# The first row tile's keys made inside the last block's epilogue, in a four-layer graph network

## The diff under test

The first row tile (r = 0) leaves the loop of tiles. Blocks 0 to 3 of its keys are made in banks 3 to 6 right after `spread_d` of the last block and ahead of its `squares`; blocks 4 to 6 in banks 3 to 5 after `squares`, once the first four are copied; block 7 in bank 6 once the last block's z and squares are there. ScalarE copies them in three parts (4, 3 and 1 banks): the first between the last block's z bias and its halved squares. The scalar loop over the blocks is cut by one and the last block written out. The staging of the first two z tiles moves ahead with it. The first two key buffers change places, and the counts of `key_mm` and `key_ok` shift by one.

```diff
--- before.py
+++ after.py
@@ -148,7 +148,7 @@
 
         zT = Q[:, 0:4096]
         sq_parts = Q[:, 4096:6144].bitcast(BF16)
-        keys = [Q[:, 6144:10240], Q[:, 10240:14336], Gb_flat, f2_bc[:, :]]
+        keys = [Q[:, 10240:14336], Q[:, 6144:10240], Gb_flat, f2_bc[:, :]]
         ones = Q[:, 14336:14464]
         pick = Q[:, 14464:14528].bitcast(BF16)
         z_st = [Q[:, 14528:14656], Q[:, 14656:14784]]
@@ -621,25 +621,35 @@
                 stream(b, 3, Gb, slot, landed(0),
                        {1: lambda: spread_d(b - 1), 4: lambda: squares(b - 1)})
             spread_d(NB - 1)
+
+            def key_block(b, u, j):
+                nc.tensor.matmul(bank(b), z_st[u], zT[:, j * BW:(j + 1) * BW], start=True, stop=False)
+                return nc.tensor.matmul(bank(b), pick, sq_parts[:, j * BW:(j + 1) * BW], start=False, stop=True)
+
+            pe.wait_ge(zst_ok, 1)
+            pe.wait_ge(z_ok, NB - 1)
+            pe.wait_ge(sp_ok, NB - 1)
+            for j in range(4):
+                mm = key_block(3 + j, 0, j)
+            mm.then_inc(key_mm, 1)
             squares(NB - 1)
-
-
+            pe.wait_ge(key_ok, 1)
+            for j in range(4, NB - 1):
+                mm = key_block(j - 1, 0, j)
+            mm.then_inc(key_mm, 1)
             pe.wait_ge(z_ok, NB)
             pe.wait_ge(sp_ok, NB)
             pe.wait_ge(sqc_ok, NB)
+            key_block(NB - 2, 0, NB - 1).then_inc(key_mm, 1)
 
             def keys_of(r, u):
                 pe.wait_ge(zst_ok, r + 1)
                 for h in range(2):
-                    if not (isinstance(r, int) and r == 0):
-                        pe.wait_ge(key_ok, 2 * r + (h - 1))
+                    pe.wait_ge(key_ok, 2 * r + h)
                     for j in range(4 * h, 4 * h + 4):
-                        nc.tensor.matmul(bank(j), z_st[u], zT[:, j * BW:(j + 1) * BW], start=True, stop=False)
-                        mm = nc.tensor.matmul(bank(j), pick, sq_parts[:, j * BW:(j + 1) * BW],
-                                              start=False, stop=True)
+                        mm = key_block(j, u, j)
                     mm.then_inc(key_mm, 1)
 
-            keys_of(0, 0)
             with pe.Fori(0, NT // 2 - 1) as i:
                 keys_of(2 * i + 1, 1)
                 keys_of(2 * i + 2, 0)
@@ -650,7 +660,7 @@
                 pe.wait_ge(o_sum, b)
                 turn_result(4, b)
 
-            pe.wait_ge(key_ok, 2 * NT - 1)
+            pe.wait_ge(key_ok, 2 * NT)
             stream(0, 4, Ga, slot, landed(1), {},
                    wait_table=lambda c: pe.wait_ge(g4s_ok, CT * c // GT + 1))
             with pe.Fori(1, NB) as b:
@@ -848,17 +858,21 @@
 
 
             act.wait_ge(g4_out, 16 * NB)
-            with act.Fori(0, NB) as b:
+
+            def spread_and_bias(b):
                 act.wait_ge(dbc_mm, b + 1)
                 act.wait_ge(acc_copied[3], b)
                 nc.scalar.activation(hs_flat, epi, ACT.Copy).then_inc(dbc_ok, 1)
                 act.wait_ge(acc_copied[3], b + 1)
                 nc.scalar.activation(zb, yT[:, :], ACT.Identity, bias=b31_c).then_inc(zb_ok, 1)
+
+            def half_squares(b):
                 act.wait_ge(sq_mm, b + 1)
                 nc.scalar.activation(yT[:, :], epi, ACT.Copy, scale=-0.5).then_inc(sq_half, 1)
 
-
-            act.wait_ge(sp_ok, NB)
+            with act.Fori(0, NB - 1) as b:
+                spread_and_bias(b)
+                half_squares(b)
 
             def stage_z(r, u):
 
@@ -870,7 +884,7 @@
                 if not first:
                     act.wait_ge(i8_ok, r - (KB - 1))
                 for h in range(2):
-                    act.wait_ge(key_mm, 2 * r + (h + 1))
+                    act.wait_ge(key_mm, 2 * r + (h + 2))
                     nc.scalar.activation(keys[u][:, 2048 * h:2048 * (h + 1)], bank(4 * h, 4),
                                          ACT.Copy).then_inc(key_ok, 1)
 
@@ -890,7 +904,8 @@
             def keys_group(g):
                 for k in range(GT):
                     r = g * GT + k
-                    copy_keys(r, k % KB, first=isinstance(r, int) and r < KB)
+                    if not (isinstance(r, int) and r == 0):
+                        copy_keys(r, k % KB, first=isinstance(r, int) and r < KB)
                     if not (isinstance(r, int) and r + 2 >= NT):
                         stage_z(r + 2, k % 2)
                     if k == 2 and not (isinstance(g, int) and g == 0):
@@ -898,10 +913,20 @@
                     if k == 5 and not (isinstance(g, int) and g == 0):
                         scale_table(g - 1)
 
+            def copy_first_keys(step, j, b, n):
+                act.wait_ge(key_mm, step)
+                nc.scalar.activation(keys[0][:, j * BW:(j + n) * BW], bank(b, n), ACT.Copy).then_inc(key_ok, 1)
+
+            act.wait_ge(z_ok, 1)
+            stage_z(0, 0)
+            spread_and_bias(NB - 1)
+            copy_first_keys(1, 0, 3, 4)
+            half_squares(NB - 1)
+            stage_z(1, 1)
+            copy_first_keys(2, 4, 3, 3)
+            copy_first_keys(3, NB - 1, NB - 2, 1)
             act.wait_ge(z_ok, NB)
             act.wait_ge(g4_in, 16)
-            stage_z(0, 0)
-            stage_z(1, 1)
             keys_group(0)
             with act.Fori(1, NG - 1) as g:
                 keys_group(g)
@@ -1176,7 +1201,7 @@
 
 
             def largest(r, k):
-                hold(dve, (key_ok, 2 * r + 2))
+                hold(dve, (key_ok, 2 * r + 3))
                 nc.vector.max(kval[:, k, :], keys[k % KB]).then_inc(v8_ok, 1)
 
             def places(r, k):
```

## The computation

```python
def _L3_gnn_ref(x, A, W1, b1, W2, b2, sigma, k):      # N = 4096, D = 128, k = 4
    def _lap_mul(A, x):
        d = 1.0 / jnp.sqrt(jnp.sum(A, axis=-1))
        return d[:, None] * (A @ (d[:, None] * x))
    z = _lap_mul(A, x) @ W1 + b1
    z = jax.nn.leaky_relu(z, negative_slope=0.1)
    sq = jnp.sum(z * z, axis=-1)
    d2 = sq[:, None] + sq[None, :] - 2.0 * (z @ z.T)
    d2 = jnp.maximum(d2, 0.0)
    S = jnp.exp(-jnp.sqrt(d2 + 1e-10) / (2.0 * sigma))
    ranks = jnp.argsort(jnp.argsort(-S, axis=-1), axis=-1)
    S = jnp.where(ranks < k, S, 0.0)
    A2 = S + A
    return _lap_mul(A2, x) @ W2 + b2
...
    h = jnp.maximum(_layernorm(x, axis=-1), 0.0)
    x = x + _L3_gnn_ref(h, adj, ...)
```

## Baseline

| | |
|---|---|
| median of 3 runs | 1828.97 us (1826.57 to 1829.82) |
| the profiled execution's own time, and its span | 1830.24 us, 1828.5 us |
| TensorE busy | 1667.7 us (91%) |
| VectorE busy | 1308.7 us (72%) |
| ScalarE busy | 1015.4 us (56%) |
| MAX8 (L1180), FIND_INDEX8 (L1184), mean of one | 4413 ns, 4419 ns |
| wait of the first MAX8 for keys (ScalarE L874) | 14.4 us |
| last aggregation's matmuls (L446, table_a) | 221.3 us |

### Its profile

How to read it: one execution, slowest core, us unless ns; L and a number is a source line. 1 busy time by engine, 2 the same in 40 slices (tenths; PEclk the granted TensorE clock), 3 DMA queues, 4 the chain that set the end, 5 groups by cost and what they waited for, 6 DMA issues and landing times.

```text
span 1828.5 us, 16487 instructions
## 1 busy us (share of the span) xinstructions
PE 1667.7 (91%) x5732; PEld 949.9 (52%) x5732; DVE 1308.7 (72%) x1255; ACT 1015.4 (56%) x818; POOL 316.5 (17%) x241
## 2 busy tenths in 40 slices
PE   5979999999885688888888899999899999999998
PEld 3634444444332577777777754444344444444443
DVE  4798887788878999999999602212289999963331
ACT  2598888887999888888988710000044544500000
POOL 1000000000223111212112112000001010157770
PEclk9989999999998898899998999999899999999999
DMA  9788888887562333344333469888600000099994
GB/s 327 239 293 299 278 279 287 277 285 278 181 204 95 130 147 144 144 146 183 144 144 144 147 217 319 276 281 276 196 0 0 12 0 11 11 305 356 362 366 138
DMA packets 158571, 362.09 MB, mean 198 GB/s; under 512 B 8481, under 2 KB 17569, under 8 KB 154289
## 3 DMA queue, kind: packets, MB, share of 16 engines
q1 hardware_dynamic: 112466, 276.86, 44.0%
q10 hardware_dynamic: 40176, 69.74, 11.5%
q0 software_dynamic: 5872, 14.75, 2.5%
HBM read 355.01 MB, written 6.31 MB: 198 GB/s over the span
## 4 chain that ended last, share of the span: by engine, by line
PE 56%; DVE 22%; issue 12%; ACT 8%; DMA 1%; POOL 1%; SPq 0%; DVEq 0%; ACTq 0%; POOLq 0%
PE ps L446 23%; PE ps L420 11%; PE ps L433 10%; DVE work L1180 7%; PE ps L559 3%; DVE adj_ring L1108 3%; DVE adj_ring L1105 3%; PE ps L551 3%; ACT adj_ring L795 3%; DVE work L1184 3%; ACT work_small L791 1%; DVE work L1049 1%; ACT work L805 1%; ACT work L791 1%; PE ps L478 1%
## 5 line engine op out<-in xcount | busy, mean ns | idle before, releaser
L637 PE MATMUL ps<-work 128*128 128x512 f32 x512 | 264.2, 598 | 4.7 <-ACT work L866 4.7
L420 PE MATMUL ps<-adj_ring,table_a 128*128 128x512 f32 x512 | 231.5, 598 | 2.0 <-DVE table_a L980 1.0
L559 PE MATMUL ps<-work,table_a 128*128 128x256 f32 x1024 | 229.6, 383 | 2.9 <-ACT table_a L713 2.9
L551 PE MATMUL ps<-ident,adj_ring 128*128 128x128 f32 x1024 | 148.1, 306 | 89.2 <-ACT adj_ring L795 53.2
L446 PE MATMUL ps<-adj_ring,table_b 128*128 128x512 f32 x512 | 223.5, 593 | 1.6 <-POOL work L1303 1.6
L446 PE MATMUL ps<-adj_ring,table_a 128*128 128x512 f32 x512 | 221.3, 592 | 1.1 <-ACT table_a L887 1.1
L433 PE MATMUL ps<-work,table_b 128*128 128x512 f32 x432 | 201.2, 614 | 12.6 <-ACT work L755 12.6
L559 PEld LDWEIGHTS ps<-work,table_a 128*128 128x128 f32 x1024 | 194.8, 193 | 28.9 <-ACT table_a L713 3.1
L551 PEld LDWEIGHTS ps<-ident,adj_ring 128*128 128x128 f32 x1024 | 132.3, 158 | 105.0 <-ACT adj_ring L795 56.8
L1273 POOL TENSOR_TENSOR small<-small,columns 128x4 f32<-128x4 f32 x16 | 57.8, 3614 | 639.2 <-DVE small L1000 639.2
L446 PEld LDWEIGHTS ps<-adj_ring,table_a 128*128 128x128 f32 x512 | 96.7, 190 | 120.4 <-issue 120.4
(11 more groups left out here) (168 smaller groups left out, 2151.9 us busy)
## 6 DMA issues: line engine op xcount, KB each, us to landing
adj_ring<-in_adjT SPq DMA_DIRECT2D x192, 1024.0 KB, 6.4
adj_ring<-in_adjT ACTq DMA_DIRECT2D x64, 1024.0 KB, 5.6
adj_ring<-in_adj SPq DMA_DIRECT2D x32, 2048.0 KB, 7.6
work<-in_inlT SPq DMA_DIRECT2D x8, 512.0 KB, 12.4
x_feat<-in_x SPq DMA_DIRECT2D x4, 512.0 KB, 10.4
f_bc<-f_row SPq DMA_DIRECT2D x1, 2048.0 KB
table_plain<-h_stage POOLq DMA_DIRECT2D x8, 256.0 KB, 3.9
table_a<-table_plain POOLq DMA_DIRECT2D x1, 2048.0 KB, 15.8
```

The costliest lines, as they stand in the source:

```text
L420: mm = nc.tensor.matmul(bank(0), Ga[:, CT * c + k, :], A[:, n % STREAMS, k * BW:(k + 1) * BW], start=False, stop=c == NC - 1 and k == CT - 1)
L551: mm = nc.tensor.transpose(turn[q % 2][:, t, :], row_of(r)[:, j * P:(j + 1) * P], ident[:, :])
L559: mm = nc.tensor.matmul(acc(g, h * 256, 256), Ga[:, j, :], src[:, j - NT // 2 * part, :], start=j == 0, stop=j == NT - 1)
L637: nc.tensor.matmul(bank(j), z_st[u], zT[:, j * BW:(j + 1) * BW], start=True, stop=False)
```

## Measured

Run time went down by 0.65%.

The changed kernel took 1816.7 us (median of 4 runs, 1816.44 to 1818.2) against 1829.38 us before (4 runs beside it): ratio 0.9935, 95% interval 0.9922 to 0.9948. The profiled execution took 1816.8 us with a span of 1815.1 us.

A forecast was written before the change was run, and what follows sets the result against it. The prediction took the second tile's start on TensorE to set the end; starting it 11.9 us earlier, with the table about 12 us earlier too, gave 1829.0 - 12 = 1817, stated as 1817.2 us, range 1815.0 to 1821.5.

The forecast's parts named there:

- the second tile's start on TensorE as what sets the end: TensorE makes 31 tiles without a pause from 1331.11 to 1597.50 us, so tile 1's start was claimed to set the end.
- VectorE's path as moving along: VectorE, at 9.0 us a tile, gets tile 0 near 1320, so the scaled table comes about 12 us earlier as well.
- Halved squares 0.8 us earlier: After ScalarE's four-bank copy, ending about 1313.8, its halving was to start about 0.8 us earlier than 1314.71.
- Split of 4.26 us: The split of the last block's squares, counted from the halving's start, was to take 4.26 us as before, ending near 1318.1.
- Three more blocks inside the split: On TensorE, tile 0's key blocks 4 to 6 were to fit into the split, from 1314 to 1317.3.
- Second tile 11.9 us earlier: Tile 1's keys on TensorE were to start at about 1319.2 instead of 1331.11, 11.9 us earlier.
- The table wait of 1.08 us kept nearly whole: TensorE's 1.08 us wait for the scaled table, after its key tiles, was to stay nearly whole.
- all this needs the full clock: TensorE's clock was to stay full, its gaps now 0.4 and 1 us; before, it fell after 3.89 us idle.
- The prediction's price for a fallen clock: If TensorE's clock fell all the same, blocks of 2.1 us would leave a gain of 5 to 6 us (1823).
- The way to slower: Broken-up work keeps TensorE at half clock through two tiles or more, 8.6 us lost on each, near 1834; slower: chance 0.02.

## Review

### Why the prediction was right

**The main cause, and its parts.** The first row tile's keys left the serial chain between the last block's epilogue and the search. From the last spread of the degree scale to the second tile's keys it took 24.60 us before and 12.64 us after; the last aggregation resumed 12.3 us earlier, and the median fell by 12.7 us (1829.38 to 1816.7 us; the interval of the ratio is 9.5 to 14.3 us). Two things make up the 12.3. With the old order and TensorE's waits filled by idle products, the granted clock stayed at 1.00 instead of 0.52 in the chain, and the aggregation resumed 4.3 us earlier (the kernel took 1825.34 us): that is the clock's part. The other 8.0 us are seven key blocks of 1.07 us (7.5 us) taken out of the chain, a shorter hand-over behind the split (0.10 instead of 0.48 us, since ScalarE's staging of the z tiles no longer stands between; it was not tried alone), and 0.4 us less of the wait for the scaled table, less 0.28 us for the halved squares, which start that much later than with idle products. Experiments bear the blocks out too: at full clock, with none, four and seven of the eight blocks made early, the second tile starts 20.27, 16.48 and 12.64 us behind the spread.

**The bound.** The prediction took the second tile's start on TensorE as what sets the end. This step was too narrow: VectorE's search sets it. Six kernels by their traces, us from the last spread of the degree scale (the two with four early blocks were profiled twice, with the same figures to 0.02 us):

| | second tile's keys start | first MAX8 | second MAX8 | last aggregation goes on |
|---|---|---|---|---|
| before | 24.60 | 26.83 | 35.81 | 312.83 |
| before, with idle products in TensorE's waits | 20.27 | 22.50 | 31.49 | 308.52 |
| four blocks early | 19.53 | 20.11 | 30.44 | 307.49 |
| four blocks early, with idle products | 16.48 | 17.07 | 27.40 | 304.46 |
| changed (seven blocks early) | 12.64 | 13.59 | 23.45 | 300.51 |
| changed, first MAX8 held back | 12.63 | 19.45 | 28.44 | 305.47 |

In every row the aggregation goes on 277.0 us behind the second MAX8 (277.02 to 277.06). Behind the second tile's keys it is 287.9 to 288.3 us in five rows and 292.8 us in the last, where VectorE alone was held back, by 5.9 us, and the kernel took 1821.79 us. VectorE needs 8.97 us a tile and TensorE 8.59, and TensorE waits for the table in all of them; in the first five rows it is 0.70 to 1.09 us, so TensorE's own path is only that much shorter. TensorE's blocks counted because they decide when VectorE's keys land: in the kernel before the first tile's (the second MAX8 follows the first 8.98 us later without a wait), in the changed kernel the second tile's (it waits 0.80 us for them). The prediction named VectorE's path as moving along, which is what made its sum hold.

**The terms.** Halved squares 0.8 us earlier: measured 1.0 (from 8.20 to 7.17 us behind the spread). Split of 4.26 us: measured 4.22. Three more blocks inside the split: they ran there and ended before it. Second tile 11.9 us earlier: measured 11.96. The table wait of 1.08 us kept nearly whole: it fell to 0.71, so the aggregation gained 12.3 and not 11.9 us. Before, VectorE was still busy with the first tile when the second one's keys landed and began it 0.4 us later; now it stands idle for 0.80 us and begins as they land. So of the 13.2 us by which the first tile's keys reached VectorE earlier, 12.4 count. That the median came within 0.5 us of the predicted 1817.2 us is in part luck: the runs of the kernel before alone spread over 6.7 us (1825.47 to 1832.21). What bears the sum out is the traces, counted from the spread: 12.3 us against the 12 of the prediction.

**The clock.** The condition "all this needs the full clock" held: the gaps that are left, 0.32 and 0.68 us, kept it at 1.00. That it would have cost was shown too. With four early blocks alone, TensorE stood idle for 4.65 us, the clock fell to 0.53 for three blocks, and the second tile came 6.9 us later than in the changed kernel; with that wait filled it came 3.8 us later. That leaves 3.1 us for the clock, in the traces of two executions each, to 0.01 us the same. The times of those two kernels (1822.53 and 1822.25 us) did not show the difference. The prediction's price for a fallen clock, a gain of 5 to 6 us instead of 12, was not measured, since the clock never fell in the changed kernel. Where it fell it cost 3.1 us (four early blocks) and 4.3 us (the order before), so by these a gain of some 8 to 9 us would have been left, an estimate; the prediction's 6 to 7 us are some six slow blocks, and never more than three came behind one idle time. The Trainium skill, "TensorE: Matmul & The Clock Gate", section "Why this matters for your kernels", advises against longer idle gaps between bursts of matmuls, lest the clock fall back to its lower level. The traces agree in that it fell after 3.89 and 4.65 us idle, and stayed after 0.32, 0.68 and 1.21 us. In one kernel (VectorE's first MAX8 held back) it fell after 2.11 us as well.

**The way to slower** was a clock that stays at half through whole tiles. No run showed it; even the worst chain here was back at 1.00 after three slow key blocks.

**What remains open.** How the granted clock is decided was not tried. The stretch in front of the last spread scattered between 1304.54 and 1307.72 us in eight executions of kernels that are alike there. It is there already when the third aggregation starts, 242.8 us ahead of the last spread (1061.8 to 1064.9 us); its cause was not found.

### What to carry to other kernels

Where a stage hands over through a serial chain, look for the part of the next stage's first piece that needs none of the chain's last result, here seven of eight column blocks, and put it into the idle time of the engine that both stages load. Such a filling pays twice when the idle time would have halved TensorE's clock: read the granted clock of the stretch behind the gap to see the second part. Count the gain on each engine that feeds the end: here the engine with the longest queue (VectorE) set it, and the first piece came 0.8 us earlier than was of use, for the second one was not there. And count from a common event close to the change: the scatter in front of it was as large as a quarter of the effect.

### What the runs showed of the hardware that was not expected

- After either long idle time in front of keys three key blocks were slow: in the kernel before, after 4.75 us idle, three took 6.32 us, and with four blocks early, after 4.65 us, 6.17 us; at full clock three take 3.2 us. In the kernel before the clock was low for longer in all, from 1311.45 to 1325.7, because two idle times followed each other (3.89 us before the squares, 4.75 us before the keys) with only the squares between.
- With VectorE's first MAX8 held back, TensorE's clock went down (0.66 over the 4 us behind) after only 2.11 us idle; of the 4.1 us that the keys lost there, some 1.8 us were slow blocks (three took 5.0 us, at full clock 3.2).
- A delay on VectorE showed on TensorE less where its data are waited for (0.9 us more there) than inside the keys (4.1 us), through ScalarE's fixed order: ScalarE sat 6.54 us in a wait for a group's distances with keys ready to copy. TensorE's rows alone would have put the loss on the keys, while the end had moved with VectorE's second MAX8.
